# Two transformer layers on one core: table look-up of the first MLP's weights by masks and predicated copies

**Profiler page.** One profiled execution on the slowest core, in us unless ns is written; L12 is line 12 of the kernel. 1 busy time (PEld: TensorE's weight loads), 2 busy tenths in 40 slices (PEclk: granted clock), 3 DMA queues, 4 the chain that ended last, 5 costly groups with the idle time before them and its releaser, 6 DMA issues. The chain is left out here.

```text
span 740.7 us, 11661 instructions
## 1 busy us (share of the span) xinstructions
PE 690.4 (93%) x4316; PEld 505.9 (68%) x4320; DVE 583.5 (79%) x1086; ACT 377.5 (51%) x795; POOL 209.2 (28%) x232
## 2 busy tenths in 40 slices
PE   7999999899999899999899979999987989899896
PEld 4888878788888788888788757888754443333225
DVE  7669998889998689998899996459677968778403
ACT  2565554455553555553755534346531455566673
POOL 6124111362312133212321113817135711111120
PEclk9999999999999999999999999999999999999999
DMA  5200010100010100000000004400979200000001
GB/s 199 79 1 1 1 37 2 60 2 0 3 35 1 61 1 1 1 1 1 1 1 1 0 1 120 109 0 35 204 172 227 48 3 1 3 3 1 2 1 58
DMA packets 14104, 27.36 MB, mean 37 GB/s; under 512 B 1832, under 2 KB 6952, under 8 KB 13920
## 3 DMA queue, kind: packets, MB, share of 16 engines
q1 hardware_dynamic: 13616, 24.25, 12.5%
q0 software_dynamic: 432, 2.36, 1.5%
HBM read 24.66 MB, written 4.21 MB: 39 GB/s over the span
## 5 line engine op out<-in xcount | busy, mean ns | idle before, releaser
L930 ACT ACTIVATE pth<-ps 128x512 fp32r<-128x512 f32 x144 | 82.8, 597 | 90.8 <-PE ps L1532 69.9
L916 ACT ACTIVATE prob<-ps,nmin 128x128 f32<-128x128 f32 (+7 forms) x128 | 94.0, 742 | 47.9 <-DVE nmin L1165 47.4
L739 POOL CAST oh<-on 128x512 fp32r<-128x512 f32 x32 | 27.3, 854 | 312.5 <-DVE on L1185 312.5
L1124 DVE SCALAR_TENSOR_TENSOR w<-hit,lut_sb,w 128x576 f32<-128x576 bf16 x128 | 110.1, 860 | 1.5
L1302 DVE TENSOR_REDUCE low<-ps 128x1 f32<-128x512 f32 (+3 forms) x192 | 95.8, 550 | 19.0 <-PE ps L1415 18.8
L1176 DVE TENSOR_TENSOR ptl<-ps,pth 128x512 fp32r<-128x512 f32 x144 | 95.7, 682 | 15.2 <-ACT pth L930 15.0
L1039 ACT ACTIVATE pt<-ps 128x512 f32<-128x512 f32 (+3 forms) x192 | 81.4, 497 | 43.1 <-PE ps L1415 42.2
L1165 DVE TENSOR_REDUCE nmin<-ps 128x1 f32<-128x640 f32 (+6 forms) x88 | 88.8, 1018 | 11.7 <-PE ps L1415 11.4
L1532 PE MATMUL ps<-ident,prob 128*128 128x128 f32 x576 | 81.7, 274 | 2.6 <-DVE ptl L1176 2.3
L1532 PEld LDWEIGHTS ps<-ident,prob 128*128 128x128 f32 x576 | 66.2, 140 | 14.4 <-DVE ptl L1176 6.9
L1415 PE MATMUL ps<-qs,ks 99*128 99x512 bf16 (+3 forms) x192 | 58.7, 336 | 10.5 <-DMA qs<-rows 6.2
(11 more groups left out here) (219 smaller groups left out, 1567.7 us busy)
## 6 DMA issues: line engine op xcount, KB each, us to landing
qs<-scratch SPq DMA_DIRECT2D x24, 128.0 KB, 8.8
ks<-scratch SPq DMA_DIRECT2D x24, 128.0 KB, 10.0
wq_st<-wqk SPq DMA_DIRECT2D x4, 640.0 KB, 4.3
idx_st<-idx SPq DMA_DIRECT2D x4, 576.0 KB, 4.9
wo_st<-wo SPq DMA_DIRECT2D x4, 512.0 KB, 3.3
share<-shares SPq DMA_DIRECT2D x4, 512.0 KB, 6.8
acc<-x SPq DMA_DIRECT2D x2, 512.0 KB, 4.4
w_st<-w SPq DMA_DIRECT2D x1, 1024.0 KB, 6.2
```

The source lines that it names most:

```text
L739: pool.tensor_copy(oh[:, u % 2, :], on[:]).then_inc(osplit, 1)
L916: ins = act.activation(probabilities(i, h), unit_scores(i, h0)[:, k, :, :], ACT.Exp, scale=-1.0, bias=nmin[:, i % 2, h:h + 1], accum_out=s ...
L930: act.activation(pth[:, b % PT_RING, :], src, ACT.Copy).then_inc(tr_h, 1)
L1124: dve.scalar_tensor_tensor(out=piece, in0=hit[:, half, :], scalar=lut_sb[:, j:j + 1], in1=piece, op0=ALU.mult, op1=ALU.add).then_inc(s_pie ...
```

**Timings so far.**

| | before |
|---|---|
| time, median of 3 | 743.36 us (742.45 to 751.65) |
| profiled execution: time, span | 742.41 us, 740.7 us |
| TensorE busy | 690.4 us, 93% |
| VectorE busy | 583.5 us, 79% |
| ScalarE busy | 377.5 us, 51% |
| GpSimd busy | 209.2 us, 28% |
| granted TensorE clock, mean | 0.995 |

**Reference program.**

```python
x = L0_attn_x                                   # (1, 1024, 256) float32
xn = layernorm(x)
x = x + attention0(xn) + ffn0(xn)               # 16 heads of 128, 4 key/value heads, causal
xn = layernorm(x)
x = x + attention1(xn) + ffn1(xn)               # 16 heads of 16; shared expert and 8 routed ones

def ffn0(x, lut, gate_idx, up_idx, down_idx):   # indices 0..15, int32; lut has 16 float32
    gate = x @ lut[gate_idx].T                  # (688, 256) weights
    up = x @ lut[up_idx].T
    return (silu(gate) * up) @ lut[down_idx].T  # (256, 688) weights
```

**Change tried.** ScalarE gets the steps L too. It casts the indices to bfloat16, writes the whole piece of w0 with entry 0 (scale 0, bias lut[0]), and for each entry j from 1 to 15 and each half writes a mask relu(index + 1 - j), which is nonzero where the index is at least j, into a ring of three, two steps ahead of VectorE. VectorE overwrites w0 with entry j where the mask is nonzero; later entries overwrite earlier ones. The clearing of w0 on GpSimd goes, and a short table of the 16 biases comes in its place. The steps with j = 0 are empty on VectorE.

```diff
-        hit = ra.tile("hit", [P, 2, PIECE // 2], BF16)
+        from_on = ra.tile("from_on", [P, MASKS, PIECE // 2], BF16)      # MASKS = 3, LOOK_UPS = 2 * (LUT - 1)
...
-            pool.memset(w0[:], 0.0).then_inc(s_pool, 1)
+            pool.iota(below_i[:], [[-1, LUT]], base=1, channel_multiplier=0).then_inc(s_below, 1)
+            pool.wait_ge(s_below, 1)
+            pool.tensor_copy(below[:], below_i[:]).then_inc(s_below, 1)
...
+            def index_masks(g, n):                                      # ScalarE, at each step L
+
+                if n == 0:
+                    act.wait_ge(s_idx, (g + 1) * 16)
+                    if g > 0:
+                        act.wait_ge(s_mask, g * LOOK_UPS)
+                    act.activation(idxb[:], idx_st[:], ACT.Copy).then_inc(s_idxb, 1)
+                    act.wait_ge(s_idxb, g + 1)
+                    act.wait_ge(s_lut, 16)
+                    act.wait_ge(s_below, 2)
+                    act.activation(w0[:, g * PIECE:(g + 1) * PIECE], idxb[:], ACT.Identity, scale=0.0,
+                                   bias=lut_sb[:, 0:1]).then_inc(s_first, 1)
+                m = n + 2
+                if m == 2 * LUT or m == 2 * LUT + 1:
+                    return
+                if m >= 2 + MASKS:
+                    act.wait_ge(s_piece, g * LOOK_UPS + m - 1 - MASKS)
+                elif g > 0:
+                    act.wait_ge(s_piece, g * LOOK_UPS)
+                cols = slice(m % 2 * (PIECE // 2), (m % 2 + 1) * (PIECE // 2))
+                act.activation(from_on[:, m % MASKS, :], idxb[:, cols], ACT.Relu,
+                               bias=below[:, m // 2:m // 2 + 1]).then_inc(s_mask, 1)
...
-                if n == 0:
-                    dve.wait_ge(s_idx, (g + 1) * 16)
-                    dve.tensor_copy(idxb[:], idx_st[:]).then_inc(s_idxb, 1)
-                    dve.wait_ge(s_idxb, g + 1)
-                    compare(0)
-                dve.wait_ge(s_piece, g * (4 * LUT) + 2 * n + 1)
-                dve.scalar_tensor_tensor(out=piece, in0=hit[:, half, :], scalar=lut_sb[:, j:j + 1], in1=piece,
-                                         op0=ALU.mult, op1=ALU.add).then_inc(s_piece, 1)
-                if n + 1 < 2 * LUT:
-                    compare(n + 1)
+                if j == 0:
+                    return
+                dve.wait_ge(s_mask, g * LOOK_UPS + n - 1)
+                if j == 1:
+                    dve.wait_ge(s_first, g + 1)
+                else:
+                    dve.wait_ge(s_piece, g * LOOK_UPS + n - 3)
+                dve.copy_predicated(piece, from_on[:, n % MASKS, :].bitcast(I16),
+                                    lut_sb[:, j:j + 1].broadcast_to([P, PIECE // 2])).then_inc(s_piece, 1)
```

More of the change, by code:

```diff
@@ L13 @@
 I32 = mybir.dt.int32
+I16 = mybir.dt.int16
 U32 = mybir.dt.uint32
@@ L39 @@
 PIECE = 3 * WCOLS // G
+MASKS = 3
+LOOK_UPS = 2 * (LUT - 1)
 H1 = 16
@@ L187, in sem @@
             return ctx.enter_context(nc.semaphore(name))
-        SIZE = {F32: 4, F32R: 4, I32: 4, U32: 4, BF16: 2}
+        SIZE = {F32: 4, F32R: 4, I32: 4, U32: 4, BF16: 2, I16: 2}
         class Region:
@@ L224, in two_layers @@
         iota_i = keep.tile("iota_i", [P, TT, E], I32)
+        below_i = keep.tile("below_i", [P, LUT], I32)
+        below = keep.tile("below", [P, LUT], F32)
         lut_sb = keep.tile("lut_sb", [P, LUT], F32)
@@ L355, in two_layers @@
         s_lut, s_idx, s_idxb, s_piece = sem("s_lut"), sem("s_idx"), sem("s_idxb"), sem("s_piece")
+        s_below, s_first, s_mask = sem("s_below"), sem("s_first"), sem("s_mask")
         w0_h, w0_l = sem("w0_h"), sem("w0_l")
@@ L901, in group @@
                         projected(g, PROJECTIONS + st[1])
+                    elif st[0] == "L":
+                        index_masks(g, st[1])
                     elif st[0] == "W":
@@ L942, in _ @@
                 group(g)
-            act.wait_ge(s_piece, G * 4 * LUT)
+            act.wait_ge(s_piece, G * LOOK_UPS)
             for n in range(4, 6):
@@ L1196, in _ @@
                     transposed(0, 1)
-            dve.wait_ge(s_pool, 5)
+            dve.wait_ge(s_pool, 4)
             dve.wait_ge(s_lut, 16)
```

**Predicted.** The prediction took TensorE to bound the first attention except its last stretch, 418 to 452 us, which is VectorE's. Sum: 743.4 - 6.6 (last stretch) - 2 (earlier gaps) + 1.5 (masks ahead of pth), about 736 us, range 728 to 748.

**After the run.** Slower: a run takes 2.2% more time than it did.

| | before | after |
|---|---|---|
| time, median | 742.90 us (740.88 to 751.65, 4 runs) | 758.87 us (757.72 to 761.03, 4 runs) |
| profiled execution: time, span | 742.41 us, 740.7 us | 757.72 us, 756.0 us |
| TensorE busy | 690.4 us | 695.1 us |
| VectorE busy | 583.5 us | 537.0 us |
| ScalarE busy | 377.5 us | 463.3 us |

The changed kernel is slower: the ratio of the times is 1.0224, with a 95% interval of 1.0189 to 1.0260, some 16 us. That it is slower is clear; whether by more than 2% the interval leaves open. Every ratio in this document is taken over fast runs, which leaves out one execution of the kernel before (854.86 us, at a granted clock of 0.751) and one of the kernel with five masks (3759.45 us).

A forecast was written before the change was run, and what follows sets the result against it.

The forecast's parts named there:

- TensorE bounds the attention, so VectorE's relief there is nearly all off the path: Attention, 60 to 418 us: TensorE nearly always busy (274.2 of 280 us to 340), so nearly all VectorE's 65 us saves no time.
- A copy takes 750 ns, VectorE saves 65 us: VectorE's look-ups: a predicated copy estimated at 750 ns saves about 0.47 us a look-up, some 65 of 583 us.
- A mask takes 650 ns, ScalarE gets 90 us more: ScalarE in the attention: 120 masks of about 650 ns each, with casts and first entries 90 us.
- ScalarE goes to 75%, which it can hold: ScalarE's busy share of the attention rises from about 55% to 75%, claimed to be bearable.
- Masks ahead of pth, the eviction of the transposed exponentials, cost 1 to 2 us: Masks ahead of pth in ScalarE's order, on which ptl and then TensorE wait: 1 to 2 us lost.
- The look-ups of the last stretch give 6.6 us back: Attention's end, 418 to 452 us, bound by VectorE: 14 look-ups times 0.47 us save 6.6 us, under TensorE's 7.8 us gaps.
- The strongest way to the other side, 757 us: At adjacent look-ups ScalarE's mask waits for VectorE's copy; pth 0.65 us late at about 40 places: 757 us; slower, chance 0.13.
- E71: Exponential step in the list, after two row minima and two look-ups, between units 5 and 6; the prediction gave it no size.

**Why the prediction was wrong.**

The forecast was 736 us, with 728 to 748 as the range, and within 2% of before as the likely case; the kernel took 758.87 us, 1.0224 of before. **The main cause: the new steps stand in ScalarE's fixed list ahead of the exponentials (prob) on which TensorE waits, and delay them there, by the length of the masks and by a wait: a ring of three masks makes the second mask of two adjacent look-ups wait for a copy that VectorE reaches only after its row minima. With a ring of four and all the work left where it was, the kernel took 743.87 us, 15.0 us less.** Neither the wait nor the length makes the loss by itself, and a cure of either takes nearly all of it away: with the ring of three kept and masks of 32 columns in place of 576 the kernel took 742.93 us. A second part is the start of each group, where the cast of the indices, the writing of the first table entry (entry 0) and masks stood in a block of 3.7 us ahead of the exponentials: with cast and entry 0 on GpSimd the kernel took 748.98 us, 9.9 us less. With a ring of five and that together it took 737.21 us.

Point by point:

- *TensorE bounds the attention, so VectorE's relief there is nearly all off the path.* No run speaks against it. With ring and group starts cured the kernel is 743.26 - 737.21 = 6.1 us faster than before; the relief is worth at least that, as the masks still stand on ScalarE there. One place is seen by itself: at the start of group 2 the distance between two units was 22.44 us before and 18.30 us in every kernel with the masks on ScalarE, 4.1 us.
- *A copy takes 750 ns, VectorE saves 65 us.* Too good: the copy took 862 ns against the multiply-add's 860, so nothing was saved on it. What went are the compares, the casts and eight multiply-adds, and VectorE's busy time, in which instructions that overlap count once, fell by 583.5 - 537.0 = 46.5 us. The error did little to the time: with the copy in place of the multiply-add and nothing else changed the kernel took 743.00 us, 0.9991 of before.
- *A mask takes 650 ns, ScalarE gets 90 us more.* About right: 774 ns each, but of two in a row the pair took 1.43 us, and the busy time rose by 463.3 - 377.5 = 85.8 us. The Trainium skill, ScalarE: Activation LUTs, in "What ACT_TABLE_LOAD costs", gives 280 ns plus 0.833 ns per column for an instruction with a pointer bias, which makes, by estimate, 760 ns at 576 columns and 307 at 32; the traces agree, with 774 and 318 ns.
- *ScalarE goes to 75%, which it can hold.* Here the argument failed. It did go from 52% to 71% of the time between 60 and 340 us, but a share says nothing of what an instruction stands ahead of. In group 1, between the outputs of its sixth and its seventh unit, two masks stand together ahead of the exponentials: there prob started 3.78 us after its two row minima began where it had started 1.24 us after, and TensorE stood still for 1.97 us. That ScalarE cannot pass over a mask that waits is seen there: it stood idle 3.18 us in front of the mask, and for the last 1.9 us of them the minimum that prob needs was there (an estimate: 1.24 us after the minima began, as in the kernel before). The Trainium skill, TensorE: Matmul & The Clock Gate, in "Architectural detail: the array is 16× 32×32, not 1× 128×128", calls the queues of ScalarE and VectorE strict first in, first out; the trace agrees with that 3.18 us.
- *Masks ahead of pth, the eviction of the transposed exponentials, cost 1 to 2 us.* This is the step that failed and the term of the sum that was mis-sized. It left out prob, the waits for the ring and the block at the group's start. In its place stand at least 21.7 us, what the longer ring and the move to GpSimd gave back together (758.87 - 737.21). Nor was it the wait that was named: the matmuls' waits for ptl, which follows pth, hardly moved (6.8 us before, 7.5 us after), while the waits of the score matmuls for prob went from 1.9 to 16.3 us and those of their weight loads, partly at the same time, from 1.1 to 15.1 us.
- *The look-ups of the last stretch give 6.6 us back.* They did not: the lag was 15.40 us at the last unit of the attention and 14.1 us at its last addition to acc. In that stretch the ring of three holds ScalarE up five times, 9.5 us of waiting, and the copies are no shorter than what they replaced.
- *The strongest way to the other side, 757 us.* This was a rival of its own forecast: two adjacent look-ups make ScalarE wait for VectorE's copy. That is the right tie, and the time was close, but partly by luck. It let pth come late and not prob, priced that at 40 places of a third of a microsecond and made it hang on a copy of 1.2 us. The loss came with a copy of 862 ns; ScalarE waited at 21 places, 27.1 us in all, and 7.0 us of the loss lay in just two stretches. It was given a chance of 0.13, though the list of steps already had two look-ups between two row minima and an exponential (M71, M72, L, L, E71).

What is shown and what is not: that the ring's tie and the block at the group's start each cost what their cures gave back, beside masks of full length, is shown by runs. The length of the masks counts too: cut to 32 of 576 columns (which leaves most of the look-up out) the kernel took 742.93 us with the ring of three, although ScalarE waited longer (41.6 us), and 736.27 us with the ring of four, where the whole masks took 758.87 and 743.87 us. So the short ring costs 15.0 us beside long masks and 6.7 us beside short ones: 8.3 us are paid only where both meet, to within some 2 us. Which instructions carry the 7.6 us that the length costs even with the longer ring was not tried.

**What to carry to other kernels.**

When work moves to an engine with a fixed list, its share of busy time does not decide; look at each place of insertion for what stands next behind it and who waits for that, and move whole blocks (casts, first entries) off the points where the pipeline is empty. Count the places of a ring against the longest run of adjacent producers: a producer that runs two steps ahead in a ring of three waits, at the second of two adjacent steps, for the consumer's first. And look at what stands ahead of that consumer's step; here one more place of 1,152 bytes a partition was worth 15 us beside masks of full length, and 6.7 us beside short ones.

**What the runs showed of the hardware.**

A predicated copy of 128x576 float32 under a 16-bit mask, its data a column repeated with stride zero, takes 862 ns on average (807 the median), no less than the multiply-add of a bfloat16 mask into the same tile (860 ns, 810 the median).

A gap in TensorE can cost more than itself. Five windows of the changed kernel, the first three at the head of group 1 and the last two where group 3 nears its end:

```profile
140.00:144.00 4.00, 3.10 (x24) 2.57 (x24) 1.60 (x3) 3.64 (x10) 1.92 (x1) 1.00 0.27 77
144.00:148.00 4.00, 0.97 (x6) 0.73 (x4) 0.66 (x2) 4.00 (x13) 0.00 (x0) 0.94 0.60 202
148.00:152.00 4.00, 4.00 (x19) 3.16 (x19) 2.55 (x4) 2.73 (x9) 0.00 (x0) 0.63 0.00 0
...
428.00:432.00 4.00, 2.02 (x7) 1.32 (x6) 1.25 (x3) 3.45 (x7) 0.00 (x0) 0.85 0.00 0
432.00:436.00 4.00, 4.00 (x25) 3.44 (x24) 3.92 (x6) 1.89 (x4) 0.00 (x0) 0.72 0.00 0
```

After a stretch of 4 us in which TensorE was busy 0.97 us, the granted clock of the next stretch is 0.63 on average, a mixture of the two levels of 2.4 and 1.2 GHz, and the same 128x384 matmul took 0.52 us in place of 0.34. The kernel before had this at the head of group 2 (busy 1.84 of 4 us, then a clock of 0.61), which the change took away, and it had a full clock at the heads of groups 1 and 3, where the change put it. Not every gap does this: at the head of group 1 of the kernel before TensorE was busy 2.19 of 4 us, and the clock stayed at 1.00. In the profiled execution TensorE was busy 3.0 us longer in the attention than before, which by estimate is what slower matmuls added there. The clock may be part of why curing the heads gave 9.9 us where 2.4 us of work stood in the way at each of two; no run shows the clock's share by itself.
